# Six of sixteen jobs by seven block products instead of four, with the mixing placed one job sooner

**Trace summary.** The page is one execution under the profiler, slowest core; times in us unless marked ns, Lnnn a source line. Parts: engine busy times, 40 slices in busy tenths (PEclk is TensorE's granted clock), DMA queues, the critical chain, the costliest instruction groups (busy, mean ns, idle before and its releaser), DMA issues.

```text
span 523.5 us, 8358 instructions
## 1 busy us (share of the span) xinstructions
PE 517.4 (99%) x3166; PEld 314.2 (60%) x3166; DVE 397.4 (76%) x700; ACT 261.4 (50%) x460; POOL 181.9 (35%) x191
## 2 busy tenths in 40 slices
PE   8999999999999999999999999999999999999997
PEld 7445465565565665655655655656665555666686
DVE  8987776656988879698896978879775778565552
ACT  3896754446343353525436253452764876454510
POOL 1877497535143241524315143242501470000000
PEclk9999999999999999999999999999999999999999
DMA  7802020201102020110201102030171053000012
GB/s 258 342 5 41 0 42 1 41 1 22 20 1 40 2 41 0 22 21 1 41 1 20 21 1 42 1 80 1 42 140 42 1 99 84 0 24 20 0 41 82
DMA packets 45041, 22.06 MB, mean 42 GB/s; under 512 B 38828, under 2 KB 41672, under 8 KB 45000
## 3 DMA queue, kind: packets, MB, share of 16 engines
q1 hardware_dynamic: 45000, 21.52, 15.7%
HBM read 7.88 MB, written 4.19 MB: 23 GB/s over the span
## 4 chain that ended last, share of the span: by engine, by line
PE 92%; DVE 4%; ACT 2%; issue 1%; POOL 0%; ACTq 0%; DVEq 0%; POOLq 0%
PE Dn L694 27%; PE G L677 15%; PE U L677 15%; PE T L677 14%; PE U L718 5%; PE G L718 4%; PE T L718 3%; PE U L606 2%; PE T L694 1%; PE G L694 1%; PE Dn L711 1%; DVE a L1242 1%; PE T L711 1%; PE G L711 1%; PE T L590 0%
## 5 line engine op out<-in xcount | busy, mean ns | idle before, releaser
L694 PE MATMUL Dn<-wdn,act 128*128 128x256 f16 x1272 | 156.2, 273 | 0.1
L980 ACT ACTIVATE act<-a 128x512 f16<-128x512 f32 x116 | 73.1, 630 | 162.7 <-DVE a L1242 151.3
L694 PEld LDWEIGHTS Dn<-wdn,act 128*128 128x128 f16 x1272 | 124.3, 98 | 37.1 <-issue 0.5
L1247 DVE SCALAR_TENSOR_TENSOR act<-act,a 128x512 f16<-128x512 f16 x116 | 100.7, 868 | 0.1
L677 PE MATMUL G<-xT,wug 128*128 128x512 f16 x402 | 98.0, 379 | 1.0 <-ACT wug L866 0.9
L677 PE MATMUL U<-xT,wug 128*128 128x512 f16 x402 | 97.7, 379 | 0.0
L1242 DVE SCALAR_TENSOR_TENSOR a<-U,beta,sil 128x512 f32<-128x512 f32 x67 | 49.9, 745 | 45.4 <-ACT sil L1030 26.4
L677 PE MATMUL T<-xT,wug 128*128 128x512 f16 x348 | 79.8, 379 | 0.0
L677 PEld LDWEIGHTS U<-xT,wug 128*128 128x128 f16 x402 | 39.3, 98 | 47.2
L677 PEld LDWEIGHTS G<-xT,wug 128*128 128x128 f16 x402 | 39.0, 98 | 37.7 <-issue 1.9
L1030 ACT ACTIVATE sil<-G,sug 128x512 f32<-128x512 f32 x67 | 45.5, 680 | 19.8 <-PE G L677 19.6
(11 more groups left out here) (210 smaller groups left out, 633.1 us busy)
## 6 DMA issues: line engine op xcount, KB each, us to landing
xs<-in_L_attn_x_dram SPq DMA_DIRECT2D x7, 512.0 KB, 12.1
out_dram<-xs SPq DMA_DIRECT2D x14, 256.0 KB, 2.0
wn<-in_L_ffn_W_up_dram SPq DMA_DIRECT2D x4, 256.0 KB, 5.3
wn<-in_L_ffn_W_gate_dram SPq DMA_DIRECT2D x4, 256.0 KB, 5.5
wds<-in_L_ffn_W_down_dram SPq DMA_DIRECT2D x2, 512.0 KB, 7.0
xs<-in_L_attn_x_dram SPq DMA_DIRECT2D x2, 256.0 KB, 3.1
out_dram<-xs SPq DMA_DIRECT2D x4, 128.0 KB, 1.9
xT<-xhl SPq DMA_TRANSPOSE x23, 3.0
```

Source lines behind the costliest of these rows:

```text
L694: mm = pe.matmul(into[t // 2][:, (t % 2) * D:(t % 2 + 1) * D], acts[SLOT_OF[K]][:, a, t * P:(t + 1) * P], wdn[:, c, w, :], start=(c == 0 a ...
L980: sc.activation(acts[SLOT_OF[K]][:, HI], a32[:, N % NB, :], ACT.Copy, scale=1.0 / LO_UP)\
L1247: dve.scalar_tensor_tensor(acts[SLOT_OF[K]][:, LO], acts[SLOT_OF[K]][:, HI], -LO_UP, a32[:, N % NB, :], ALU.mult, ALU.add).then_inc(alo_re ...
```

**Starting point.**

| what | value |
|---|---|
| median of 3 runs | 525.42 us (525.3 to 525.48) |
| the profiled execution's own time | 525.47 us |
| its span | 523.5 us |
| PE busy | 517.4 us (99%) |
| PE weight load busy | 314.2 us (60%) |
| DVE busy | 397.4 us (76%) |
| ACT busy | 261.4 us (50%) |
| POOL busy | 181.9 us (35%) |
| mean granted TensorE clock | 1.00 |

**Reference program.**

```python
# x: (16, 256, 256) float32, that is 4096 rows of 256
x = x + 0.5 * ffn(layernorm(x))
x = x + layernorm(x) @ (Wr + Wc) + bias      # Wr, Wc upper triangular, from decays: two scans along the row
x = x + 0.5 * ffn(layernorm(x))

def ffn(x):                                  # HIDDEN 256, INTER 1024
    x = fwht(x * SU_ug) / SCALE
    x_up   = x @ W_up.T   * (Wscale_ug[:INTER] * SCALE)
    x_gate = x @ W_gate.T * (Wscale_ug[INTER:] * SCALE)
    x = silu(x_gate) * x_up
    x = fwht(x * SU_dp) / SCALE
    return x @ W_down.T * (Wscale_dp * SCALE)
```

**Change tried.**

- Ten direct jobs and three pairs (`NJC` 12 to 10, `NP` 8 to 12): jobs 10 and 11 now run in blocks too. The down projections are spread over the blocks by a table, `D_SLOTS`; the third pair uses the first pair's x buffers.
- Mixing of group g runs in job g + 2, with its statistics right behind the eviction that updates x; its last sum and the update of x follow in the next job (`mix_sum`, `mix_end`), for the last group behind the last direct chunk.
- The combinations of the gate weights are made by VectorE in job 2 instead of by GpSimd.
- The normalised second x of the first pair is made in job 8 in a buffer of its own (`XTRA`), and the first pair's seven units of x in job 9, in another order.

```diff
-    MIX_JOB = [3, 4, 5, 6, 7, 8, 9, 10]
-    MIX_OF = {j: g for g, j in enumerate(MIX_JOB)}
+    MIX_OF = {g + 2: g for g in range(NGRP)}
-    NJC = 12
-    NP = 8
+    NJC = 10
+    NP = 12
+    NS = NP // 4
+    D_SLOTS = [(1, 1, 1, 0), (1, 1, 1, 0), (1, 1, 1, 0), (1, 1, 0, 0), (1, 1, 1, 1), (1, 1, 1, 1), (0, 1, 2, 1),
+               (1, 1, 1, 1), (0, 1, 2, 1), (1, 1, 1, 1), (0, 1, 2, 1), (1, 1, 1, 1)]
+    EVICT_IN = {6: NJC, 8: NJC + 1, 10: NJC + 2}
+    IN_ORDER = [[A22, S1, A11, A12, S3, S2, S4]] + [[A11, S1, S2, A12, S3, S4, A22]] * (NS - 1)
...
+        XS_OF.append(XS_OF[0])
+        GROUPS = [(2 + 2 * i, 3 + 2 * i) for i in range(NS)]
+        B_KIND = [XTRA] + [MIX] * (NS - 1)
...
@@ scalar @@
-                if j in (1, 2) and c >= 6:
+                if j == 1 and c >= 6:
                     for t in ((T1, T3) if c == 6 else (T2, T4)):
-                        w_combo_hi(j - 1, (UP, GATE)[j - 1], t)
+                        w_combo_hi(0, UP, t)
+                if K == 2 * NC + 4:
+                    for t in (T1, T3, T2, T4):
+                        w_combo_hi(1, GATE, t)
...
-                    for u in {4: (A11, S1), 5: (S2, A12, S3), 6: (S4, A22)}.get(c, ()):
-                        x_unit_hi(u)
-                if c == 4 and j in MIX_OF:
+                    for u in {0: (A22, S1), 4: (A11, A12), 6: (S3, S2), 7: (S4,)}.get(c, ()):
+                        x_unit_hi(0, u)
+                if c == 5 and j in MIX_OF:
                     normalise(MIX, MIX_OF[j], MIX_OF[j])
@@ copies of ScalarE in a block @@
                 if v:
                     sc.wait_ge(c22_ready[kind], v)
+                elif kind == GATE:
+                    sc.wait_ge(mixu_summed, NGRP)
@@ vector @@
+            def mix_sum(g):
+                dve.wait_ge(mixu_ready, 2 * g + 2)
+                dve.wait_ge(mixv_weighted, g + 1)
+                dve.tensor_tensor(mixu, mixu, mixv, ALU.add).then_inc(mixu_summed, 1)
+
+            def mix_end(g):
+                dve.wait_ge(bias_added, g + 1)
+                dve.wait_ge(mixu_summed, g + 1)
+                dve.tensor_tensor(xs[:, g, :, :], mixx, mixu, ALU.add).then_inc(x_mix, 1)
...
+                if j == 2:
+                    if c == 0:
+                        combo_sums(dve, 1, GATE)
+                    if c == 2:
+                        combos_t(dve, 1, GATE)
+                    if c == 5:
+                        combos_lo(dve, 1, GATE)
+                if c == 0 and j >= 3:
+                    mix_sum(j - 3)
+                if c == 2 and j >= 3:
+                    mix_end(j - 3)
...
-                if c == 2 and g is not None:
+                if c == 3 and j >= 2:
+                    evict_down(j - 2)
                     dve.wait_ge(x_ffn, g * TT + TT)
                     layer_stats(MIX, g)
                     mean_var(MIX, g)
-                if c == 3 and j >= 2:
-                    evict_down(j - 2)
...
-                if c == 5 and g is not None:
+                if c == 6 and g is not None:
                     dve.wait_ge(xn_ready[MIX], g * TT + TT)
                     scan(1, xn[:, MIX], mixv, 0, mixv_ready)
                     scan(1, xn[:, MIX], mixv, 1, mixv_ready)
-                if c == 6 and g is not None:
+                if c == 7 and g is not None:
                     dve.wait_ge(mixp_ready, g + 1)
                     scan(0, mixp, mixu, 0, mixu_ready)
                     scan(0, mixp, mixu, 1, mixu_ready)
...
             act_lo(KC - 1, KC - 1)
+            mix_sum(NGRP - 1)
+            mix_end(NGRP - 1)
             for v in range(NP):
-                if v == 6:
-                    evict_down(NJ - 4)
+                if v in EVICT_IN:
+                    evict_down(EVICT_IN[v])
...
-                if v == 0:
+                if v % 4 == 0 and i < NS:
                     dve.wait_ge(x_mix, NGRP)
-                    layer_stats(MIX, 7)
-                    mean_var(MIX, NGRP + 1)
+                    layer_stats(MIX, GROUPS[i][1])
+                    mean_var(MIX, B_LN[i])
```

More of the change, by code:

```diff
@@ L135, in macaron_kernel @@
         bias = sb("bias", [P, D])
[L136 to L141, removed]
+        stats = sb("stats", [P, 3, TT, 6])
+        mv = sb("mv", [P, 3, TT, 2])
+        ve = sb("ve", [P, 3, TT])
+        nmean = sb("nmean", [P, 3, TT])
+        rstd = sb("rstd", [P, 3, TT])
+        nmr = sb("nmr", [P, 3, TT])
         mhalf = sb("mhalf", [P, TT])
@@ L156, in macaron_kernel @@
         coli = sb("coli", [P, P], I32)
-        par = sb("par", [P, P], I32)
-        part = sb("part", [P, P], I32)
+        par = xs0[:, 0, 0, 0:2 * P].bitcast(I32)
+        part = xs0[:, 0, 1, 0:2 * P].bitcast(I32)
         had = sb("had", [P, P])
@@ L198, in macaron_kernel @@
         Tf = wn8[:, 4:8].rearrange("p t (q f) -> p t q f", q=4)
-        S_OF = {S1: wn8[:, 0], S2: wn8[:, 1], S3: wn8[:, 2], S4: wn8[:, 3]}
+        wb6 = wb[:, :, :, :, :].rearrange("p a b c d -> p (a b c d)").rearrange("p (u s) -> p u s", u=6)
+        S_OF = [{S1: a[:, 0], S2: a[:, 1], S3: a[:, 2], S4: a[:, 3]} for a in (wb6, wn8, wn8)]
+        xn_x = wb6[:, 4:6].rearrange("p u (t d) -> p (u t) d", d=D)
+        xn_of = [xn[:, PREP], xn[:, MIX], xn_x]
         p5c = {GATE: wn8[:, 4], UP: wn8[:, 5]}
@@ L219, in macaron_kernel, with x_source, unit_at, place_of @@
         sils = [sil[:, i] for i in range(NB)] + [silx[:, :]]
[L221 to L225, removed]
+        XS_OF.append(XS_OF[0])
+        GROUPS = [(2 + 2 * i, 3 + 2 * i) for i in range(NS)]
+        B_KIND = [XTRA] + [MIX] * (NS - 1)
+        B_LN = [0] + [NGRP + i for i in range(NS - 1)]
+        def x_source(i, u):
+            if u in S_OF[i]:
+                return S_OF[i][u].rearrange("p (t k) -> p t k", t=TT)
+            k, half_d = {A11: (PREP, 0), A12: (PREP, 1), A22: (B_KIND[i], 1)}[u]
+            return xn_of[k][:, :, P * half_d:P * half_d + P]
+        def unit_at(n):
+            return n // XU, IN_ORDER[n // XU][n % XU]
+        def place_of(i, u):
+            return XU * i + IN_ORDER[i].index(u)
         def w_block(kind, v, name, h):
@@ L315, in macaron_kernel @@
         x_mix = sem("x_mix")
-        stats_ready = [sem("stats_ready_prep"), sem("stats_ready_mix")]
-        mv_ready = [sem("mv_ready_prep"), sem("mv_ready_mix")]
+        stats_ready = [sem("stats_ready_prep"), sem("stats_ready_mix"), sem("stats_ready_xtra")]
+        mv_ready = [sem("mv_ready_prep"), sem("mv_ready_mix"), sem("mv_ready_xtra")]
         xhl_ready = sem("xhl_ready")
-        ln_small = [sem("ln_small_prep"), sem("ln_small_mix")]
+        ln_small = [sem("ln_small_prep"), sem("ln_small_mix"), sem("ln_small_xtra")]
         bias_added = sem("bias_added")
@@ L355, in x_unit_lo, with combo_sums, combos_t, combos_lo @@
             eng.wait_ge(xh_ready, n + 1)
-            eng.tensor_tensor(st[:, LO].rearrange("p (t k) -> p t k", t=TT), x_source(n % XU),
+            eng.tensor_tensor(st[:, LO].rearrange("p (t k) -> p t k", t=TT), x_source(*unit_at(n)),
                               st[:, HI].rearrange("p (t k) -> p t k", t=TT), ALU.subtract).then_inc(xl_ready, 1)
+        def combo_sums(eng, i, kind):
+            if i:
+                eng.wait_ge(tf_ready, 4 * i)
+            else:
+                eng.wait_ge(wlo_ready, 2 * NG)
+                eng.wait_ge(wd_T, 4)
+            for kb in range(KB):
+                eng.tensor_tensor(rec[:, kb], wug[:, kind, HI, kb, :], wug[:, kind, LO, kb, :], ALU.add)\
+                    .then_inc(rec_ready, 1)
+        def combos_t(eng, i, kind):
+            even, odd = ([rec[:, kb].rearrange("p (q e f) -> p q e f", q=4, e=2)[:, :, e] for kb in range(KB)]
+                         for e in range(2))
+            if i:
+                eng.wait_ge(wT_lo, 4 * i)
+            eng.wait_ge(rec_ready, 2 * i + 2)
+            eng.tensor_tensor(Tf[:, T1], odd[0], even[0], ALU.subtract).then_inc(tf_ready, 1)
+            eng.tensor_tensor(Tf[:, T3], odd[1], odd[0], ALU.subtract).then_inc(tf_ready, 1)
+            eng.wait_ge(tf_ready, 4 * i + 1)
+            eng.tensor_tensor(Tf[:, T2], odd[1], Tf[:, T1], ALU.subtract).then_inc(tf_ready, 1)
+            eng.wait_ge(tf_ready, 4 * i + 3)
+            eng.tensor_tensor(Tf[:, T4], even[1], Tf[:, T2], ALU.subtract).then_inc(tf_ready, 1)
+        def combos_lo(eng, i, kind):
+            for n, t in enumerate((T1, T3, T2, T4)):
+                eng.wait_ge(wT_hi, 4 * i + n + 1)
+                eng.tensor_tensor(wT[:, kind, :, t, LO], Tf[:, t], wT[:, kind, :, t, HI], ALU.subtract)\
+                    .then_inc(wT_lo, 1)
         block = ctx.enter_context(nc.Block())
@@ L419, in _ @@
             sp.wait_ge(up_done, KC)
+            sp.wait_ge(x_mix, NGRP)
             for u in range(XU):
                 transpose_unit(XU + u)
-            for j in range(NJC - 1, NJ - 1):
+            store(NJC - 1)
+            store(NJC)
+            sp.wait_ge(step4_done[GATE], 4)
+            sp.wait_ge(step4_done[UP], 4)
```

(133 more changed lines are left out.)

17 lines of the change are left out of this document (7 added, 10 removed).

**Outcome.** Change in run time: +1.6%.

The changed kernel takes 533.67 us, the median of four runs (532.73 to 534.89), beside 525.42 us before: a ratio of 1.0158, 95% interval 1.0146 to 1.0170. It is 8.2 us slower, where 4.4 us less were predicted.

The account below looks back on a forecast made before the run. The prediction took TensorE to bound the kernel where the change acts: 525.4 us, less 5.2 us saved by four added blocks, plus 0.8 us that may come back, gives 521.0 us, with 519.9 to 523.2 us eight times in ten.

Parts of the forecast that it names:

- That TensorE bounds the kernel and products that go shorten it by their time: Gate and up products: each of four added blocks saves 1.3 us, 5.2 us in all, if other engines keep up.
- What may come back: VectorE's fuller job 2, the change to blocks and a third pair together cost 0.8 us.
- Job 2: Gate combinations, about 7 us, make VectorE about full; three PSUM banks let TensorE run two chunks ahead; within the 0.8 us.
- The change to blocks: Last mixing's sums come ahead of the first block's additions, where TensorE was said to wait 0.47 us; within the 0.8 us.
- The third pair: In the blocks: a third pair brings another change like the one to blocks; within the 0.8 us.
- The way to the other side: Eight mixing jobs: VectorE over two chunks behind, TensorE waits 0.8 us in each, 6.4 us: 526.6 us; slower overall 0.07.

**Why the prediction missed.**

The main cause of the slowdown: VectorE, the second busiest engine, comes late at two places where TensorE has no other work to turn to. In jobs 2 and 3 this costs 5.1 us, because VectorE now makes the gate weights' combinations in job 2, ten operations and 9.5 us: with them left out the kernel took 528.56 instead of 533.67 us. The first mixing lies in the same job; alone it costs TensorE nothing. At the change from direct jobs to blocks it costs 7.7 us on the starts of TensorE's pieces, because the last mixing now lies in the last direct job, together with the seven low halves of x: with GpSimd's three operations of that mixing made small it took 528.03 us, with VectorE's four scans made small 527.32 us, and with both and without the combinations 521.06 us.

**That TensorE bounds the kernel and products that go shorten it by their time: right.** Four blocks were to save 1.3 us each, 5.2 us. With the two sites relieved the kernel took 521.06 us, 4.4 us under the 525.42 us before, and TensorE's trace there still shows a new wait of 0.7 us. That kernel leaves out work of VectorE, GpSimd and ScalarE, and none of TensorE's. That it lands on the predicted 521.0 us is no sign that the prediction's 0.8 us for what may come back was right.

**What may come back, put at 0.8 us: the step that failed.** The places were named (VectorE's load in job 2, the change to blocks, a third pair). They cost 5.5 us, 7.7 us and, with small change, 0.9 us on the starts of TensorE's pieces in the profiled execution, 14.1 us in all. In job 2 the wait itself was wrong, not only its size.

- *Job 2.* The prediction put the combinations at 7 us, counted VectorE's load for the whole job ("about full") and let TensorE run ahead by two chunks on three banks. The combinations took 9.5 us. That slack holds for the evictions of gate and up. It does not hold for the eviction of the down projection, whose two banks the next job's first down projection needs at once: TensorE waited 1.19 us for it in job 2, before the first mixing had begun, and 2.64 us in job 3. With the new schedule but twelve direct jobs the same two waits stood and the kernel took 529.27 us, 3.9 us above before.
- *The change to blocks.* The prediction saw only that the last mixing's sums (2.4 us) come ahead of the first block's additions, and it went by the blocks' one wait before, 0.47 us. That wait is not at the change: it stands in the second block, 23.7 us behind the start of the first, and was 0.47 us in every kernel here. The prediction did not count that this mixing's scans (4.7 us), the low halves of x, and GpSimd's operations all fall into the last chunks of the last direct job, behind which there is no further chunk to catch up in. VectorE reached the last up product 7.5 us after it was done. With twelve direct jobs, and so two jobs between the last mixing and the blocks, TensorE did not wait at the change.
- *The third pair.* Where the third pair starts, TensorE does not wait. The new wait of 0.67 us is 22.8 us earlier, while GpSimd prepares the third pair's x: one operation of VectorE takes 1.64 us beside it, and 0.68 us in the kernel with twelve direct jobs, which has no third pair and no such wait.
- *Time in which VectorE stands still.* The load was added up from its own durations, 34.82 us of a window of 40 before. But an operation of VectorE with two inputs in SBUF that met a running operation of GpSimd ended only behind it: 2.39 us instead of 0.68 with no more work. Before, one of GpSimd's three mixing operations of a job ran beside VectorE's eviction from PSUM, which stayed at 1.65 us, and the other two cost 2.7 us; in the new order all three meet operations on SBUF. In the last direct job this was 5.6 us of VectorE's lateness. In job 2 it was 5.6 us as well, between the two waits. The Trainium skill has this on its page "SBUF — State Buffer", under "SBUF: two separate sides": the pair of ports that VectorE and GpSimd share "is an exclusive lock, not a bandwidth split", held for the whole instruction, and a VectorE operation with two SBUF inputs takes part against a GpSimd operation that reads SBUF. The trace agrees: 0.68 us free, 2.39 and 2.42 us beside GpSimd's 2.35 us, and 0.72 us for the like operation with one input from PSUM (L1297) beside the same GpSimd operations.

**The way to the other side, put at 526.6 us: wrong in its mechanism and too mild.** It had VectorE fall more than two chunks behind in each of the eight mixing jobs. In jobs 4 to 8 TensorE did not wait at all, with VectorE busy for 35.7 to 37.4 of 40 us, and with the combinations left out it did not wait in jobs 2 and 3 either. The time went at the two places where VectorE had a second load.

**Not in the prediction: the clock.** In the window of 40 us with the wait of 2.64 us the granted clock was 0.96, in that behind the wait of 5.47 us 0.93. Right behind the waits, from 128 to 130 us and from 341.8 to 346 us, it was 0.50: there TensorE ran at the lower of its two levels, 1.2 GHz. Of the 13.2 us lost at the two sites in the profiled execution 9.3 us are waits that the profile names, and the other 3.9 us came mostly by the pace behind them. The Trainium skill, "TensorE: Matmul & The Clock Gate", under "Part 1: The HAM clock gate", has 1.2 GHz as the clock of an idle engine and 2.4 GHz as that of a busy one; the trace agrees in that each fall comes with a wait.

**What to carry to other kernels.**

Before moving work to a less busy engine, look for the place with the least slack in that engine's order: here it is the eviction of an accumulator that the next job needs at once, and the last chunk ahead of a change of phase, and not the engine's mean load of 76%. Where VectorE and GpSimd both work from SBUF, add to VectorE's load the time in which it stands still: here mostly 1.3 to 2.2 us for each GpSimd operation of a mixing that met a VectorE operation with two inputs in SBUF, and nothing beside an eviction from PSUM. And a saving of 1% on a full TensorE needs a margin elsewhere: a single wait of 5.5 us used up all of it.

**What the runs showed of the hardware.**

- The same small wait of 2.6 us is followed by the low clock in some executions and not in others. With the last scans small the four runs took 527.18, 527.31, 527.32 and 529.01 us; in the slowest of these, the profiled one, the distance of down projections behind the wait was 5.57 us and the window's clock 0.96. With the last GpSimd operations small the four runs took 527.13, 527.29, 528.77 and 528.79 us; the profiled execution took 527.29 us, had the same wait, 3.90 us behind it, and a clock of 1.00. The three kernels without this wait agree within 0.6 us (528.48 to 529.05, 522.99 to 523.18, 520.87 to 521.07): the gate combinations left out, this together with the last GpSimd operations small, and both with the last scans small.
- GpSimd seems to be held in turn; no run tests it. Its small operation for the reciprocal root on 128x4 elements takes 1.02 us in the kernel before and 3.27 us where it runs beside VectorE's combinations (at 87.9 us). Over the kernel its mean rose from 1045 to 1679 ns, and with the combinations left out it is still 1583 ns, so most of the rise came with the new order of the mixing. The timeline rows, first of the kernel before, then of the changed one:

```profile
178.97 1.02 POOL L446 TENSOR_TENSOR rstd<-ve,mhalf 128x4 f32<-128x4 f32 x1
```

```profile
87.87 3.27 POOL L502 TENSOR_TENSOR rstd<-ve,mhalf 128x4 f32<-128x4 f32 x1
```
